# Layer norm, candidate sums and softmax sum of a product-key expert layer moved to VectorE, eight exponentials merged into one

**Profiler page.** How to read it: one execution, slowest core, us unless ns; L and a number is a source line. 1 busy time by engine, 2 the same in 40 slices (tenths; PEclk the granted TensorE clock), 3 DMA queues, 4 the chain that set the end, 5 groups by cost and what they waited for, 6 DMA issues and landing times. The chain is left out here.

```text
span 3943.8 us, 98058 instructions
## 1 busy us (share of the span) xinstructions
PE 3360.3 (85%) x33694; PEld 2818.3 (71%) x33695; DVE 2929.5 (74%) x11408; ACT 1159.2 (29%) x2948; POOL 1735.3 (44%) x1816
## 2 busy tenths in 40 slices
PE   6999958875799999999999999687786888699998
PEld 4777735544688888888888888555553667599998
DVE  6777736666999999999999999499996443533333
ACT  1333324442222222222222222154443111122222
POOL 3222122220777777777777777532230000133333
PEclk8999968887799999999999999899997887699999
DMA  5344344442000000000000000244441002566665
GB/s 154 102 109 109 91 99 108 112 109 99 2 2 2 2 2 2 2 2 2 2 2 2 2 2 2 67 109 108 104 106 43 21 23 76 165 178 186 176 184 138
DMA packets 256027, 276.76 MB, mean 70 GB/s; under 512 B 44001, under 2 KB 200673, under 8 KB 255201
## 3 DMA queue, kind: packets, MB, share of 16 engines
q1 hardware_dynamic: 242081, 253.69, 22.2%
q0 software_dynamic: 13632, 18.91, 3.6%
HBM read 187.63 MB, written 72.29 MB: 66 GB/s over the span
## 5 line engine op out<-in xcount | busy, mean ns | idle before, releaser
L1153 POOL TENSOR_TENSOR peer_hot_v<-peer_hot_e,peer_parts 80x512 bf16<-80x512 bf16 x768 | 990.9, 1316 | 323.0 <-DVE peer_hot_e L1196 313.4
L972 PE MATMUL peer_ps_u<-peer_up,peer_g 128*128 128x256 f32 x2048 | 532.7, 407 | 0.6 <-DVE x_all L1294 0.6
L953 PEld LDWEIGHTS peer_ps_h<-peer_xnT,peer_down 128*128 128x128 f32 x4096 | 512.1, 197 | 15.2 <-issue 0.2
L953 PE MATMUL peer_ps_h<-peer_xnT,peer_down 128*128 128x128 f32 x4096 | 511.6, 280 | 0.0
L963 PE MATMUL peer_ps_w<-peer_hot_v,peer_hot_u 80*128 80x32 bf16 x12288 | 347.4, 177 | 147.3 <-DVE peer_g L1208 98.2
L963 PEld LDWEIGHTS peer_ps_w<-peer_hot_v,peer_hot_u 80*128 80x128 bf16 x12288 | 337.0, 97 | 168.9 <-issue 91.5
L972 PEld LDWEIGHTS peer_ps_u<-peer_up,peer_g 128*128 128x128 f32 x2048 | 391.8, 201 | 53.1 <-issue 1.0
L1050 ACT ACTIVATE peer_g<-peer_ps_h 128x512 f32<-128x512 f32 x256 | 152.8, 597 | 838.5 <-PE peer_ps_h L953 838.2
L1200 DVE TENSOR_TENSOR peer_hot_u<-peer_count,peer_uvT 80x2048 bf16<-80x2048 bf16 x256 | 348.9, 1363 | 0.0
L2026 POOL DMA_INDIRECT moe_xg<-moe_xn_rows,moe_source x71 | 70.2, 988 | 487.5 <-DVE moe_target L2133 455.3
L1967 PE MATMUL moe_ps_t<-moe_xgT,moe_w 128*128 128x128 f32 x2272 | 268.0, 277 | 0.0
(11 more groups left out here) (355 smaller groups left out, 7049.8 us busy)
## 6 DMA issues: line engine op xcount, KB each, us to landing
moe_w<-in_moe_w SPq DMA_DIRECT2D x142, 512.0 KB, 4.5
causal_qs<-causal_qscratch SPq DMA_DIRECT2D x32, 384.0 KB, 3.8
cross_qs<-cross_qscratch SPq DMA_DIRECT2D x32, 384.0 KB, 3.6
band_qs<-band_qscratch SPq DMA_DIRECT2D x32, 384.0 KB, 3.8
moe_w<-in_moe_w SPq DMA_DIRECT2D x8, 1024.0 KB, 11.9
causal_qscratch<-causal_part SPq DMA_DIRECT2D x32, 192.0 KB, 2.0
causal_kscratch<-causal_part SPq DMA_DIRECT2D x32, 192.0 KB, 2.0
causal_ks<-causal_kscratch SPq DMA_DIRECT2D x32, 192.0 KB, 4.3
```

The costliest lines, as they stand in the source:

```text
L953: mm = nc.tensor.matmul(ps_h[:, n % 2, k * P:(k + 1) * P], down[:, c, 4 * n + k, :], xnT[:, par, c, :], start=(c == 0), stop=(c == DC - 1))
L972: mm = nc.tensor.matmul(ps_u[:], g[:, par, v, :], up[:, v, :], start=(v == 0), stop=(v == EV - 1))
L1153: ins = nc.gpsimd.tensor_tensor(hot_v[0:SEL, n % RING, part], hot_e[0:SEL, n % RING], w, ALU.mult)
```

**Old kernel.**

| | us |
|---|---|
| time, median of 3 runs (lowest, highest) | 3939.16 (3938.58, 3945.61) |
| the profiled execution: its time / its span | 3945.61 / 3943.8 |
| busy over the span: PE / PEld / DVE / ACT / POOL | 3360.3 / 2818.3 / 2929.5 / 1159.2 / 1735.3 |

**Reference program.**

```python
def _L0_ffn_ref(x, Wq, bq, K1, K2, W_up, W_down):
    # N_HEADS = 8, N_SQRT = 64, TOPK = 10, DQ_HALF = 32
    q = (x @ Wq + bq).reshape(B, S, N_HEADS, D_QUERY)
    q1, q2 = (q[..., :DQ_HALF], q[..., DQ_HALF:])
    s1 = jnp.einsum('bshd,nd->bshn', q1, K1)
    s2 = jnp.einsum('bshd,nd->bshn', q2, K2)
    v1, i1 = jax.lax.top_k(s1, TOPK)
    v2, i2 = jax.lax.top_k(s2, TOPK)
    all_scores = (v1[..., :, None] + v2[..., None, :]).reshape(B, S, N_HEADS, TOPK * TOPK)
    all_indices = (i1[..., :, None] * N_SQRT + i2[..., None, :]).reshape(B, S, N_HEADS, TOPK * TOPK)
    vals, best = jax.lax.top_k(all_scores, TOPK)
    expert_idx = jnp.take_along_axis(all_indices, best, axis=-1)
    w_down = W_down[expert_idx]
    w_up = W_up[expert_idx]
    scores = jax.nn.softmax(vals, axis=-1)
    h = jnp.einsum('bsd,bshkd->bshk', x, w_down)
    h = jax.nn.gelu(h, approximate=False) * scores
    return jnp.einsum('bshk,bshkd->bsd', h, w_up)
...
x = x + _L0_ffn_ref(_layernorm(x, axis=-1), ...)
```

**Change tried.** The layer norm of tile t+2 and the five candidate sums of tile t+1 go from GpSimd's queue to VectorE's, the norm to the start of the turn and the sums behind the first pair of one-hot compares. ScalarE's eight exponentials with accumulated sums become one over all 80 elements, and VectorE sums them in a new reduction. The semaphore roots_ready goes.

```diff
--- before.py
+++ after.py
@@ -885,7 +885,6 @@
         gw_ready = sem("gw_ready")
         up_done = sem("up_done")
         x_used = sem("x_used")
-        roots_ready = sem("roots_ready")
         step = sem("step")
         pstep = sem("pstep")
         block = ctx.enter_context(nc.Block())
@@ -1052,9 +1051,7 @@

             def exps(t):
                 act.wait_ge(exp_in, t + 1)
-                for h in range(NQ):
-                    ins = nc.scalar.activation(ew[:, h, :], ew[:, h, :], ACT.Exp, accum_out=es[:, h, :])
-                ins.then_inc(exp_out, 1)
+                nc.scalar.activation(ew[:], ew[:], ACT.Exp).then_inc(exp_out, 1)

             def take_code(t):
                 act.wait_ge(cand_ready, t + 1)
@@ -1119,30 +1116,6 @@
                 steps.link(nc.gpsimd.tensor_tensor(rest[0:SEL, 1, :], rest[0:SEL, 0, :], parts[0:SEL, par, 1, :], ALU.subtract))
                 steps.link(nc.gpsimd.tensor_copy(parts[0:SEL, par, 2, :], rest[0:SEL, 1, :]))

-            def norm(t):
-                wait(pool, xt_done, t)
-                nc.gpsimd.tensor_scalar(xn[:], x_all[:, t, :], mean[:, t, :], rstd[:, t, :], ALU.subtract,
-                                        ALU.mult).then_inc(xn_ready, 1)
-
-            def candidates(t):
-                pool.wait_ge(halves_done, t + 1)
-                wait(pool, code_ready, t)
-                dst, one, two = (x.rearrange("p k h n -> p (k h) n") for x in (cand[:], ranks[:, 0], ranks[:, 1]))
-                rows = 2 * NQ
-
-                off = 0
-                a = 0
-                while a < TOP:
-                    nb = PAIRS[a]
-                    na = sum(x == nb for x in PAIRS)
-                    ins = nc.gpsimd.tensor_tensor(
-                        dst[:, :, off:off + na * nb].rearrange("p r (a b) -> p r a b", b=nb),
-                        one[:, :, a:a + na].unsqueeze(3).broadcast_to((P, rows, na, nb)),
-                        two[:, :, 0:nb].unsqueeze(2).broadcast_to((P, rows, na, nb)), ALU.add)
-                    off += na * nb
-                    a += na
-                ins.then_inc(cand_ready, 1)
-
             def hots(t, par, n):
                 if n == 0:
                     split(t, par)
@@ -1154,18 +1127,10 @@
                 ins.then_inc(v_ready, 1)

             def first():
-                pool.wait_ge(roots_ready, 1)
-                norm(0)
-                norm(1)
-                candidates(0)
                 for n in range(AHEAD):
                     hots(0, 0, n)

             def macro(t, par):
-                if there(t + 2):
-                    norm(t + 2)
-                if there(t + 1):
-                    candidates(t + 1)
                 for n in range(NCH):
                     if n < NCH - AHEAD:
                         hots(t, par, n + AHEAD)
@@ -1181,11 +1146,15 @@
             steps = Steps(dve, step)
             stats.vector(dve, steps)
             dve.wait_ge(loaded, 16 * NLOAD)
-            nc.vector.tensor_copy(count[:], iota[:].unsqueeze(2).broadcast_to((P, P, 2))).then_inc(roots_ready, 1)
-            dve.wait_ge(roots_ready, 1)
+            steps.link(nc.vector.tensor_copy(count[:], iota[:].unsqueeze(2).broadcast_to((P, P, 2))))
             nc.vector.memset(cand[:, 0, :, NPAIR:NPAD], LOW)
             steps.link(nc.vector.memset(cand[:, 1, :, NPAIR:NPAD], 0.0))
             steps.again()
+
+            def norm(t):
+                wait(dve, xt_done, t)
+                nc.vector.tensor_scalar(xn[:], x_all[:, t, :], mean[:, t, :], rstd[:, t, :], ALU.subtract,
+                                        ALU.mult).then_inc(xn_ready, 1)

             def hots(t, par, n):
                 if n == 0:
@@ -1238,8 +1207,26 @@
                                             ALU.mult, ALU.add)
                     nc.vector.tensor_copy(ranks[:, 1, 1, :, 0:TOP], besti[:, 1:2 * NQ:2, 0:TOP]).then_inc(halves_done, 1)

-            def best_eight(t):
+            def candidates(t):
+                dve.wait_ge(halves_done, t + 1)
+                dst, one, two = (x.rearrange("p k h n -> p (k h) n") for x in (cand[:], ranks[:, 0], ranks[:, 1]))
+                rows = 2 * NQ
+
+                off = 0
+                a = 0
+                while a < TOP:
+                    nb = PAIRS[a]
+                    na = sum(x == nb for x in PAIRS)
+                    ins = nc.vector.tensor_tensor(
+                        dst[:, :, off:off + na * nb].rearrange("p r (a b) -> p r a b", b=nb),
+                        one[:, :, a:a + na].unsqueeze(3).broadcast_to((P, rows, na, nb)),
+                        two[:, :, 0:nb].unsqueeze(2).broadcast_to((P, rows, na, nb)), ALU.add)
+                    off += na * nb
+                    a += na
+                ins.then_inc(cand_ready, 1)
                 dve.wait_ge(cand_ready, t + 1)
+
+            def best_eight():
                 for h in range(NQ):
                     ins = nc.vector.max(tv[:, h, 0:8], cand[:, 0, h, :])
                 steps.link(ins)
@@ -1280,6 +1267,7 @@
             def choices(t):
                 dve.wait_ge(exp_out, t + 1)
                 wait(dve, uvw_done, t)
+                steps.link(nc.vector.tensor_reduce(es[:], ew[:], AX.X, ALU.add))
                 steps.link(nc.vector.reciprocal(er[:], es[:]))
                 nc.vector.tensor_tensor(uvw[:, 2, :].rearrange("p (h k) -> p h k", h=NQ), ew[:],
                                         er[:].broadcast_to((P, NQ, TOP)), ALU.mult)
@@ -1301,9 +1289,12 @@
             HALVES = {3: (0, 2), 4: (2, 4), 5: (4, 8), 6: (8, 12), 7: (12, 16)}

             def first():
+                norm(0)
+                norm(1)
                 for a in range(0, 2 * NQ, 4):
                     halves(0, a, a + 4)
-                best_eight(0)
+                candidates(0)
+                best_eight()
                 next_eight()
                 places(0)
                 lookup(0)
@@ -1317,6 +1308,8 @@
             def macro(t, par):
                 if there(t - 2):
                     add(t - 2)
+                if there(t + 2):
+                    norm(t + 2)
                 for n in range(NCH):
                     if n < NCH - AHEAD:
                         hots(t, par, n + AHEAD)
@@ -1329,8 +1322,10 @@
                     if there(t + 2) and n in HALVES:
                         halves(t + 2, *HALVES[n])
                     if there(t + 1):
+                        if n == 0:
+                            candidates(t + 1)
                         if n == 1:
-                            best_eight(t + 1)
+                            best_eight()
                         if n == 2:
                             next_eight()
                             places(t + 1)
```

**Estimate beforehand.** VectorE was taken to bound the peer_ stage. Additions of 1.7 us less 0.8 us returned, net +0.9 us in 31 tiles, make +28 us; less about 3 us in the prologue, +25 us: 3964 us, range 3943 to 3988.

**Effect.** New time over old: 1.0095, so slower.

| | before | after |
|---|---|---|
| time, median (lowest, highest), us | 3940.99 (3938.58, 3945.61) | 3980.01 (3976.94, 3989.72) |
| ratio to before, 95% interval | | 1.0095, [1.0078, 1.0112] |
| one turn (tile) in VectorE's queue, us | 47.47 | 48.82 |
| first to last `hot_u` compare of the stage, us | 1491.0 | 1529.4 |

The kernel is slower by 39 us. A turn is one pass of the loop over the tiles. Its length here is the mean over 27 or 28 turns, from one add of the output (`x_all<-peer_ps_u`) to the next in the timeline.

What follows compares the result with a forecast made beforehand.

Steps and rivals of the forecast that it cites:

- VectorE bounds the stage, so its additions come in one for one: In the peer_ stage: VectorE, busy 97.56 of 100 us, has an in-order, practically full queue; added work lengthens the tile equally.
- The additions are 1.7 us a turn: VectorE's new work per tile: norm 0.35 us, five candidate sums with wait 1.05 us, exponential sum with wait 0.3 us.
- A free GpSimd gives 0.8 us of contention back: At the tile's start: half of 1.3 us of lengthened VectorE compares, and a little more, returns, about 0.8 us.
- Net +0.9 us in 31 turns, +25 us in all: Peer_ stage: additions less returned contention give +28 us over 31 tiles; with the prologue's gain, +25 us.
- The prologue gains 3 us: Serial prologue: candidate sums of 1.05 instead of 2.79 us and one exponential instead of eight save about 3 us.
- The other side: the contention goes altogether, 1.7 us a turn, and gives 3930 us: Tile's start: all contention, 1.7 us, goes and pays for the additions; prologue and TensorE gains give 3930 us; faster 0.12.

**Why the prediction came out right, and which term of it was wrong.**

**The main cause.** The kernel lost 39 us because VectorE's in-order queue, the limit of the stage at 97% busy, was given 1.50 us more work in a turn, and nearly nothing came back for what GpSimd and ScalarE gave up. (A turn is one pass of the loop over the tiles; the norm is made in 30 of the 32 turns, the sums and the reduction in 31.) With the same work merely added to VectorE, into scratch tiles, and the other engines left as they were, the kernel took 3977.4 us against 3941.25 us (1.0086 [1.0066, 1.0106]), a turn of 48.90 us where the change has 48.82 us. With GpSimd's norm and candidate sums cut to two tiny copies and nothing added to VectorE, it took 3941.9 us, the same as before (0.9996 [0.998, 1.0011]). The two together account for the whole result within a few us.

**VectorE bounds the stage, so its additions come in one for one.** Right. VectorE was busy for 97.6 us of 100 before and 97.0 after. The turn grew from 47.47 to 48.82 us, 1.35 us, of which 31 turns make 42 us; the stretch from first to last one-hot compare grew by 38.4 us, from 1491.0 to 1529.4 us.

**The additions are 1.7 us a turn.** 0.2 us too much. Norm 0.32 us (0.35 forecast), sums with the wait behind them 0.91 us (1.05), reduction 0.27 us (0.3). The price of one element read off two neighbouring widths was good: the sums took 0.79 us where they were added without a wait (0.9 forecast), so the wait was about 0.12 us (0.15 forecast). Nothing is left over for one exponential instead of eight to have given back inside the turn, since 1.50 us in and 0.18 us out make the 1.35 us within 0.03 us; it was not run by itself.

**A free GpSimd gives 0.8 us of contention back.** This is the step that failed. In a turn VectorE writes eight pairs of one-hot compares, `hot_e` of 512 elements (0.34 us undisturbed, start to start) and `hot_u` of 2048 (1.13 us), and each pair sets off three products on GpSimd (`hot_v`). The sixteen compares of a turn took 13.57 us before and 13.39 us after: 0.18 us. With GpSimd's norm and sums cut to two tiny copies and nothing added to VectorE, they took 13.54 us. The reason given, that the slow compares waited for a backlog left by the candidate sums, was half true: they waited for GpSimd, but for the products that the first pair of compares sets off itself. The second pair follows 2.4 us behind the first in the changed kernel (1.5 us where GpSimd alone was relieved), and the three products of the first take 4.75 us where no second pair meets them (4 us without the sums beside them). Freeing GpSimd made the products start earlier, and the collision moved: before, the second pair took 0.49 and 1.96 us and `hot_e` of the third 0.80 us; after, the second pair takes 1.07 and 1.98 us and the third is undisturbed. The candidate sums on GpSimd do cost something beside compares: in the changed kernel with the sums alone put back there, the compares took 13.78 us, 0.39 us more, and the turn 48.30 us, since VectorE was rid of 0.91 us. Cutting the products of that first pair from three to one, VectorE's queue untouched, brought the second `hot_u` from 1.98 to 1.14 us, the turn to 47.94 us and the kernel to 3951.8 us.

**Net +0.9 us in 31 turns, +25 us in all.** The relief was put 0.6 us too large and the additions 0.2 us too large, which took off a third of the error: +1.35 us a turn and +39 us. The direction and the range held, since even the full 0.8 us did not pay for the additions.

**The prologue gains 3 us.** Not seen. From the conversion of the index table to the first `hot_u` it took 57.21 us before and 56.0 us after, 1.2 us less; but three variants that leave the changed kernel's prologue almost as it is took 55.4, 56.0 and 57.2 us, so a gain of this size is not told from none.

**The other side: the contention goes altogether, 1.7 us a turn, and gives 3930 us.** It did not: with GpSimd relieved and nothing added, 0.03 us of the 1.7 us came back. It needed the compares to be alone, and that hangs on the order in VectorE's own queue. Moving 4 us of VectorE's own other work ahead of the second pair made that pair undisturbed (0.34, 1.13 us) but the third pair and a later 16-bit compare stalled instead, 49.49 us a turn and 3987.7 us; splitting it over the gaps ahead of the second and the third pair gave 48.28 us and 3966.7 us. Neither of these two orders was free of collisions; whether one exists is open.

What collided and what did not can be read beside a page: the Trainium skill, "GPSIMD Engine Reference", section Key points, says that GpSimd shares its SBUF interfaces with VectorE and contends with VectorE instructions in a two-port mode or with two SBUF inputs. This case's traces agree: the compares, which read two SBUF tensors, went from 0.34 to 1.07 us and from 1.13 to 1.98 us, and held a product of 1.04 us for 1.96 us, while in the changed kernel the multiplication that reads one of its inputs from PSUM took 0.68 us alone and beside a product, and the max over 64 elements of one SBUF tensor 209 ns alone and beside one.

**What to carry to other kernels.**

Where an in-order engine is 97% busy, price the work moved onto it by start-to-start distances and add it in full; count as given back only what a run measures in which the lighter engine loses its work and nothing else changes. Here that run gave 0.03 us a turn, where lengthened compares in the trace had suggested 0.8 us. The stalls here were set by which instructions overlap, so before taking relief from a lighter neighbour, write down when its instructions will run in the new order: a neighbour that starts earlier can collide just as long. The same holds for reordering: filler put into one gap is missing from the next.

**What the runs showed of the hardware that was not expected.**

- A GpSimd product of 80x512 bf16 (`hot_v`) alone took 1.04 us; started beside VectorE's 1.21 us compare it took 1.96 us, and beside that compare and the five sums 2.75 us. The holding-up goes both ways: VectorE's compare waits for the product in flight (up to 0.85 us), GpSimd's product for VectorE's instruction.
- Three products took 3.96 us whenever they began inside one `hot_u`, which is 1.96 + 2 x 1.0 us. The mean of 1316 ns on the page before is a mixture, as 504 of the 768 products took 1.04 us, nearly all others 1.2 us or about 2 us.
- The norm, 256 elements of one fp32 SBUF tensor with two scalars from SBUF, took 404 ns on VectorE, hardly less than the 414 ns of an add of the same width that reads PSUM, and 1.22 us on GpSimd.
